# Graph attention: leaky_relu formed on VectorE, one exponential per tile

### Which function is being tuned?

```python
def _L1_gnn_ref(x, a, w, a_src, a_dst):          # x: 8 x 1024 x 128, a: 1024 x 1024
    h = jnp.einsum('bnf,fo->bno', x, w)
    e_src = jnp.einsum('bno,o->bn', h, a_src)
    e_dst = jnp.einsum('bno,o->bn', h, a_dst)
    e = jax.nn.leaky_relu(e_src[:, :, None] + e_dst[:, None, :], negative_slope=0.2)
    e = jnp.where((a > 0)[None, :, :], e, -jnp.inf)
    alpha = jax.nn.softmax(e, axis=-1)
    return jnp.einsum('bij,bjo->bio', alpha, h)
```

### What was edited?

For each tile VectorE first forms max(d + 0.8 s, 0.2 d) from two rows d and 0.2 d (leaky), where the source score is scaled by 0.8 through its weight; this is leaky_relu of s + d less 0.2 s, which is constant along a row. A second pass subtracts it from the mask with the row minimum (score), and ScalarE takes one exponential with scale -1, the minimum as bias and the row sum. GpSimd's pair_coefficients, e2 and the maximum pass are gone. The transpose waits for the exponential, and the wait for the buffer's earlier transpose (p_tr) moves from score to leaky. In the lists of steps the leaky passes stand as shown; ScalarE's list has one exponential wherever it had two, and the drain is changed likewise.

```diff
-            @for_batches
-            def pair_coefficients(b, p):
-
-                cols = slice(2 * p, 2 * p + 2)
-                base = COEF_STEPS * b + PAIR_STEPS * p
-                t0, t1, t2, t3, m = (ct[:, k, cols] for k in range(5))
-                wait(pool, scored, T * b + 2 * p + 2)
-                wait(pool, s_ready, b + 1)
-                wait(pool, exps, T * (b - 1) + 2 * p + 2)
-                wait(pool, coef_step, base)
-                nc.gpsimd.tensor_tensor(t0, s_col[:, cols], dm[:, cols], ALU.add).then_inc(coef_step, 1)
-                pool.wait_ge(coef_step, base + 1)
-                nc.gpsimd.tensor_tensor(t2, t0, slopes[:, cols], ALU.mult).then_inc(coef_step, 1)
-                nc.gpsimd.tensor_scalar(t1, t0, 0.0, 1.0 - SLOPE, ALU.max, ALU.mult).then_inc(coef_step, 1)
-                pool.wait_ge(coef_step, base + 3)
-                nc.gpsimd.tensor_tensor(m, t1, t2, ALU.add).then_inc(coef_step, 1)
-                nc.gpsimd.tensor_tensor(t3, s_col[:, cols], slopes[:, cols], ALU.mult).then_inc(coef_step, 1)
-                pool.wait_ge(coef_step, base + 5)
-                nc.gpsimd.tensor_tensor(b1[:, cols], s_col[:, cols], m, ALU.subtract).then_inc(coef_step, 1)
-                nc.gpsimd.tensor_tensor(b2[:, cols], t3, m, ALU.subtract).then_inc(coef_step, 1)
 
             @for_batches
             def u2_low(b):
...
             @for_batches
             def spread_d(b, h):
-                wait(act, scored, T * b)
+                wait(act, leaky_done, T * b)
                 k, n = side(f"D{h}", b)
                 act.wait_ge(side_full[k], n + 1)
+                nc.scalar.activation(d2_row[:, h * HALF:(h + 1) * HALF], side_bank[k][:, :], ACT.Copy, scale=SLOPE)
                 nc.scalar.activation(d_row[:, h * HALF:(h + 1) * HALF], side_bank[k][:, :],
                                      ACT.Copy).then_inc(side_free[k], 1)
 
             @for_batches
-            def exponentials(b, i):
-
-                n = T * b + i
-                wait(act, coef_step, COEF_STEPS * b + PAIR_STEPS * (i // 2 + 1))
-                wait(act, p_max, n - 1)
-                nc.scalar.activation(e2[:, i % 2, :], tm[:, i % 4, :], ACT.Exp,
-                                     bias=b2[:, i:i + 1], scale=SLOPE).then_inc(e2_done, 1)
-                act.wait_ge(e2_done, n + 1)
-                nc.scalar.activation(tm[:, i % 4, :], tm[:, i % 4, :], ACT.Exp,
-                                     bias=b1[:, i:i + 1]).then_inc(exps, 1)
+            def exponential(b, i):
+
+                wait(act, scored, T * b + i + 1)
+                if i == 0:
+                    wait(act, rinv_done, b)
+                nc.scalar.activation(tm[:, i % 4, :], tm[:, i % 4, :], ACT.Exp, bias=dm[:, i:i + 1], scale=-1.0,
+                                     accum_out=rsum[:, i:i + 1]).then_inc(exps, 1)
 
...
-                w_step(nc.vector.tensor_tensor_reduce(junk[:, 0, :], w_stage[:, 1, :], w_stage[:, 2, :], 1.0, 0.0,
+                w_step(nc.vector.tensor_tensor_reduce(junk[:, 0, :], w_stage[:, 1, :], w_stage[:, 2, :], 1.0 - SLOPE, 0.0,
...
             @for_batches
-            def score(b, i):
-
-                wait(dve, *drained("D1", b))
+            def leaky(b, i):
+
+                if i == 0:
+                    wait(dve, *drained("D0", b))
+                    wait(dve, *drained("D1", b))
+                    wait(dve, s_ready, b + 1)
                 wait(dve, p_tr, T * b + i - 3)
                 if known(b) and b == 0 and i == 2:
                     wait(dve, *drained("L0w1", 1))
+                nc.vector.scalar_tensor_tensor(out=tm[:, i % 4, :], in0=d_row[:, :], scalar=s_col[:, i:i + 1],
+                                               in1=d2_row[:, :], op0=ALU.add, op1=ALU.max).then_inc(leaky_done, 1)
+
+            @for_batches
+            def score(b, i):
+
+                wait(dve, leaky_done, T * b + i + 1)
+                wait(dve, exps, T * (b - 1) + i + 1)
                 nc.vector.memset(wait_cell[:, i % 4:i % 4 + 1], 0.0)
-                nc.vector.tensor_tensor_reduce(tm[:, i % 4, :], mask[:, i, :], d_row[:, :], 1.0, -3.4e38,
-                                               ALU.add, ALU.max, dm[:, i:i + 1]).then_inc(scored, 1)
-
-            @for_batches
-            def maximum(b, i):
-
-                if i == 0:
-                    wait(dve, rinv_done, b)
-                wait(dve, exps, T * b + i + 1)
-                nc.vector.scalar_tensor_tensor(out=tm[:, i % 4, :], in0=tm[:, i % 4, :], scalar=1.0,
-                                               in1=e2[:, i % 2, :], op0=ALU.mult, op1=ALU.max,
-                                               accum_out=rsum[:, i:i + 1]).then_inc(p_max, 1)
+                nc.vector.tensor_tensor_reduce(tm[:, i % 4, :], mask[:, i, :], tm[:, i % 4, :], -1.0, 3.4e38,
+                                               ALU.add, ALU.min, dm[:, i:i + 1]).then_inc(scored, 1)
 
             @for_batches
             def pt_low(b, i):
...
             def copy_s(b):
                 wait(dve, *drained("h1_2", b))
-                wait(dve, coef_step, COEF_STEPS * b)
                 nc.vector.tensor_copy(s_col[:, :], h1s[:, :, C]).then_inc(s_ready, 1)
 
             @for_batches
             def invert_sums(b):
-                wait(dve, p_max, T * (b + 1))
+                wait(dve, exps, T * (b + 1))
...
                 copy_s(0)
+                leaky(0, 0)
+                leaky(0, 1)
                 score(0, 0)
+                leaky(0, 2)
                 score(0, 1)
+                leaky(0, 3)
                 score(0, 2)
-                maximum(0, 0)
 
             def iteration(t):
                 score(t, 3)
                 pt_low(t - 1, 7)
-                maximum(t, 1)
+                leaky(t, 4)
                 split_g(t + 2)
                 evacuate_lo(t + 1, "hT", 0, u_hi, u_lo, t_hi)
                 score(t, 4)
                 evacuate_lo(t + 1, "hT", 1, u_hi, u_lo, t_hi)
                 pt_low(t, 0)
-                maximum(t, 2)
+                leaky(t, 5)
                 score(t, 5)
-                maximum(t, 3)
                 residual1(t - 1, 0)
                 evacuate_lo(t + 2, "L0p", 0, ot_hi, ot_lo, o0_hi)
                 pt_low(t, 1)
                 residual1(t - 1, 1)
                 norm_stats(t - 1, 2)
-                maximum(t, 4)
                 evacuate_lo(t + 2, "L0p", 1, ot_hi, ot_lo, o0_hi)
                 residual0(t + 2, 0)
+                leaky(t, 6)
                 score(t, 6)
                 residual0(t + 2, 1)
+                leaky(t, 7)
                 score(t, 7)
                 norm_stats(t + 2, 1)
                 pt_low(t, 2)
-                maximum(t, 5)
                 pt_low(t, 3)
                 split_u2(t - 1)
                 node_scores(t - 1, 0)
+                copy_s(t + 1)
+                leaky(t + 1, 0)
+                leaky(t + 1, 1)
                 score(t + 1, 0)
-                maximum(t, 6)
-                maximum(t, 7)
                 score(t + 1, 1)
-                copy_s(t + 1)
                 combine_moments(t - 1)
                 invert_sums(t)
                 pt_low(t, 4)
@@ -1234,44 +1198,42 @@
                 pt_low(t, 5)
                 evacuate_lo(t - 1, "L2p", 0, ot_hi, ot_lo, o2_hi)
                 node_scores(t - 1, 1)
-                maximum(t + 1, 0)
+                leaky(t + 1, 2)
                 add_hw(t - 1)
                 evacuate_lo(t - 1, "L2p", 1, ot_hi, ot_lo, o2_hi)
                 residual2(t - 1, 0)
                 score(t + 1, 2)
                 residual2(t - 1, 1)
+                leaky(t + 1, 3)
                 pt_low(t, 6)
...
             @for_batches
             def turn_p(b, i):
                 n = T * b + i
-                wait(pe, p_max, n + 1)
+                wait(pe, exps, n + 1)
                 wait(pe, p_lo, n - 1)
```

More of the change, by code:

```diff
@@ L185, in build @@
         h1_lo = sb("h1_lo", [P, N], f32r)
-        e2 = sb("e2", [P, 2, N])
+        d2_row = sb("d2_row", [P, N])
+        prod = sb("prod", [P, N])
         tm = sb("tm", [P, 4, N])
@@ L195, in build @@
         s_col = sb("s_col", [P, T])
[L196 to L199, removed]
         d_raw = sb("d_raw", [P, T])
@@ L266, in build @@
         s_ready = sem("s_ready")
-        scored, coef_step, exps = sem("scored"), sem("coef_step"), sem("exps")
-        e2_done = sem("e2_done")
-        p_max, p_tr, p_hi, p_lo = sem("p_max"), sem("p_tr"), sem("p_hi"), sem("p_lo")
+        leaky_done, scored, exps = sem("leaky_done"), sem("scored"), sem("exps")
+        p_tr, p_hi, p_lo = sem("p_tr"), sem("p_hi"), sem("p_lo")
         pv_done, av_read, rinv_done = sem("pv_done"), sem("av_read"), sem("rinv_done")
@@ L286, in build @@
         LN_STEPS = [11, 10, 10]
-        PAIR_STEPS = 7
-        COEF_STEPS = PAIR_STEPS * PAIRS
         def norm_coefficients(eng, s, l, rs, n_b, stats_sem, have, step_sem, base, scale_col,
@@ L451, in _ @@
```

(54 more changed lines are left out.)

### Where does the old version spend its time?

How to read it: one execution, slowest core, us unless ns; L and a number is a source line. 1 busy time by engine, 2 the same in 40 slices (tenths; PEclk the granted TensorE clock), 3 DMA queues, 4 the chain that set the end, 5 groups by cost and what they waited for, 6 DMA issues and landing times.

```text
span 889.8 us, 13444 instructions
## 1 busy us (share of the span) xinstructions
PE 806.0 (91%) x4513; PEld 699.9 (79%) x4513; DVE 563.4 (63%) x1499; ACT 446.2 (50%) x778; POOL 297.4 (33%) x610
## 2 busy tenths in 40 slices
PE   5596597999999999999978779899999999999998
PEld 4485497978988888889777768688888888888886
DVE  5433669899998988998997987862232453222211
ACT  6423679577776865766676656751121453011100
POOL 2451346565646465655253246410010210000000
PEclk9995698999999989989999979999999999999999
DMA  7010020101100110010010121003000010000011
GB/s 262 1 48 24 1 72 1 49 1 48 49 29 20 47 47 21 27 48 24 1 48 1 69 92 52 1 1 119 1 1 0 25 37 24 13 0 1 1 48 47
DMA packets 24022, 31.10 MB, mean 35 GB/s; under 512 B 1312, under 2 KB 18720, under 8 KB 23968
## 3 DMA queue, kind: packets, MB, share of 16 engines
q1 hardware_dynamic: 23968, 30.41, 9.9%
HBM read 17.83 MB, written 12.58 MB: 34 GB/s over the span
## 4 chain that ended last, share of the span: by engine, by line
PE 63%; DVE 14%; issue 11%; POOL 5%; ACT 4%; DMA 1%; SPq 1%; DVEq 0%; ACTq 0%; POOLq 0%
PE tr L1580 29%; PE side L1406 5%; PE side L1399 5%; PE side L1408 5%; PE tr L1370 3%; DVE junk L1076 3%; ACT hn L627 3%; PE pv_bank L1492 3%; DVE tm L1016 2%; PE side L1421 2%; PE side L1423 2%; PE side L1422 2%; DVE pt_lo L1025 2%; DVE st L948 2%; DVE xb L1104 1%
## 5 line engine op out<-in xcount | busy, mean ns | idle before, releaser
L1580 PE MATMUL tr<-uu_hi,at_lo 128*128 128x512 f32 x384 | 149.8, 390 | 0.0
L1580 PE MATMUL tr<-uu_lo,at_hi 128*128 128x512 f32 x384 | 149.5, 389 | 0.0
L1580 PE MATMUL tr<-uu_hi,at_hi 128*128 128x512 f32 x384 | 149.4, 389 | 0.0
L741 ACT ACTIVATE uu_hi<-v 128x512 fp32r<-128x512 f32 x32 | 20.2, 631 | 154.5 <-DVE v L1165 154.5
L1007 DVE CUSTOM_DVE_ANT_0 tm<-mask,d_row 128x1024 f32<-128x1024 bf16 x64 | 89.1, 1395 | 1.3 <-issue 1.3
L1165 DVE TENSOR_TENSOR v<-tr,v 128x512 f32<-128x512 f32 x32 | 22.1, 691 | 104.2 <-PE tr L1580 104.2
L1016 DVE SCALAR_TENSOR_TENSOR tm<-tm,e 128x1024 f32<-128x1024 f32 x64 | 80.0, 1259 | 7.9 <-ACT tm L677 7.7
L1580 PEld LDWEIGHTS tr<-uu_lo,at_hi 128*128 128x128 f32 x384 | 72.1, 188 | 15.0
L1580 PEld LDWEIGHTS tr<-uu_hi,at_lo 128*128 128x128 f32 x384 | 72.1, 188 | 14.9
L1580 PEld LDWEIGHTS tr<-uu_hi,at_hi 128*128 128x128 f32 x384 | 72.1, 188 | 14.8
L1370 PE MATMUL tr<-ident,tm 128*128 128x128 f32 x512 | 73.2, 290 | 9.1 <-DVE tm L1016 5.1
(11 more groups left out here) (181 smaller groups left out, 2043.4 us busy)
## 6 DMA issues: line engine op xcount, KB each, us to landing
a_nat<-in_adj SPq DMA_DIRECT2D x8, 512.0 KB, 8.4
x_scratch<-xa SPq DMA_DIRECT2D x8, 512.0 KB, 4.7
xb<-x_scratch SPq DMA_DIRECT2D x8, 512.0 KB, 3.3
x_scratch<-xb SPq DMA_DIRECT2D x8, 512.0 KB, 2.6
xg<-x_scratch SPq DMA_DIRECT2D x8, 512.0 KB, 5.8
out<-xg SPq DMA_DIRECT2D x16, 256.0 KB, 2.3
xc<-in_x SPq DMA_DIRECT2D x7, 512.0 KB, 3.9
tm<-in_x SPq DMA_DIRECT2D x1, 512.0 KB, 9.9
```

The source lines that it names most:

```text
L1580: last = nc.tensor.matmul(ring[n % 4][:, :], w[:, j, i * P:(i + 1) * P], m[:, j, :], start=(j == 0 and w is at_lo), stop=(j == T - 1 and m ...
```

### How long did it take before?

| | before |
|---|---|
| median of 3 runs | 888.74 us (888.08 to 892.94) |
| span of the profiled execution | 889.8 us |
| TensorE matmul busy | 806.0 us (91%) |
| VectorE busy | 563.4 us (63%) |
| ScalarE busy | 446.2 us (50%) |
| GpSimd busy | 297.4 us (33%) |
| 235 to 310 us: TensorE, VectorE, ScalarE, GpSimd busy of 75 | 71.22, 70.42, 56.23, 41.55 us |

### Did it help?

The edit cost 4.9% of the run time.

| | before | after |
|---|---|---|
| median | 890.84 us (4 runs, 888.08 to 896.81) | 934.55 us (4 runs, 932.79 to 939.98) |
| ratio to before | | 1.049, 95% interval 1.043 to 1.055 |
| span of the profiled execution | 889.8 us | 938.1 us |
| VectorE busy | 563.4 us | 569.0 us |
| ScalarE busy | 446.2 us | 386.4 us |

The kernel became 4.9% slower, 43.7 us by the medians, although ScalarE lost 59.8 us and GpSimd 64.0 us of work. VectorE works 5.6 us more. The last layer is untouched: from 680 us on before, and from 728 us on after, TensorE is busy for 206.36 of 209 and 206.70 of 210 us.

What follows compares the result with a forecast made beforehand. TensorE and VectorE were taken to hold each other in lockstep, about 61 us a batch. New waits of up to 4.5 us times seven batches, 32 us, less a quarter, gave 24 us, 913 us; predicted 912 us, range 896 to 926.

Steps and rivals of the forecast that it cites:

- no direct saving is on the path: ScalarE loses some 8 us a batch and GpSimd its small chain, but both have slack, so nothing is saved directly.
- the passes cost the same: On VectorE each tile still costs two passes of about 1.2 us, forming leaky_relu taking the place of the maximum.
- the wait of tile 2's first pass for the transpose of tile 6: Where maximum(t+1,0) stood, leaky(t+1,2) waits for a transpose, making the eviction and TensorE 2.5 us late a batch.
- tile 4's first pass waits for the transpose of tile 0: leaky(t,4) waits 2.8 us, less 0.72 of VectorE idle: 2.0 us more before the eviction the next propagation needs.
- 4.5 us times seven batches: Both VectorE waits together delay TensorE by up to 4.5 us a batch, 32 us over seven batches.
- a quarter off: Cut from 32 to 24 us for removed passes elsewhere, ScalarE's earlier evictions, and the first and last batch.
- ScalarE's earlier evictions: ScalarE's lighter load brings its evictions forward, one of three reasons for cutting 32 us to 24.
- The rival reading: Follow-up runs' rival: the two passes, their lengths and both standing ahead of the exponential cost the time; no chance given.

### Why the prediction had the wait right and the sum wrong

The main cause of the slowdown is a buffer wait that moved to an earlier place in VectorE's fixed order. The first of the two new passes writes a score buffer and must wait for TensorE's transpose of the tile four places earlier, and behind it stand evictions that TensorE itself waits for. VectorE waited 29.0 us for those transposes. With the first pass of three of the eight tiles writing a scratch row instead, and the same 64 passes, that wait fell to 2.0 us and the kernel from 934.55 to 901.25 us: 33.3 of the 43.7 us. In the profiles TensorE then idled 24.1 us less over seven batches, and the same matmuls took 15.4 us less, at a granted clock of 0.95 where it had been 0.92. Three such waits put alone into the old kernel took it from 890.02 to 928.9 us.

- The prediction said that no direct saving is on the path. No run shows one. ScalarE's busy time fell by 59.8 us and GpSimd's by 64.0 us, and the kernel became slower; with the waits gone it still took 1.1% more than the kernel before.
- It said that the passes cost the same. Nearly: the maximum took 1218 ns at the median and an accumulator read of 82, the new first pass 1280 and no such read. VectorE was busy for 5.6 us more in all.
- It said that the wait of tile 2's first pass for the transpose of tile 6 makes TensorE late by the whole 2.5 us a batch. It held: TensorE's idle time before the second half of the third layer's row products grew from 1.57 to 4.17 us, by 2.60, though in six batches and not in seven. The Trainium skill, in "Perfetto Trace Analysis", section "Optimization Strategy", says that the same gap repeating on the engine that should be saturated can mean too few buffers for the next tile. The trace agrees: the gap was 4.17 us at its longest and 25.0 us in six, and another buffer took it back to 1.6 at the longest. The old order had the same four buffers and a gap of 1.57, so the place of the wait counts as well.
- It said that tile 4's first pass waits for the transpose of tile 0, 2.0 us before the next propagation. This step failed. That pass waited in three batches only, 0.50 us at most. In its place tile 3's first pass, which the prediction left out, waited 1.04 to 1.89 us for the transpose of tile 7 in six batches. In the batch looked at, TensorE's idle time of 0.16 us became 1.57, and 0.83 us appeared at a product just before, 2.2 together; that this is close to 2.0 is luck. Mended together, the waits of tiles 3 and 4 gave back 8.7 us of TensorE's idle time, not seven times 2.0.
- It summed 4.5 us times seven batches to 32 us and took a quarter off, 24 us. The idle time that came back without the waits was 24.1 us, but not for the reasons given for the quarter: it is 16.1 us in six batches from tile 2 and the 8.7 us from tiles 3 and 4. Of the reasons, ScalarE's earlier evictions are contradicted: they came when TensorE's matmuls were done, not when ScalarE was free (it idled 92.0 us for them between 120 and 600 us).
- The step that made the sum too small is what it put at nothing: it priced the waits as idle time only, and TensorE's own matmuls as unchanged. Over the seven batches 2492 matmuls took 391.5 us where 2493 had taken 376.2, 15.3 us more, at a granted clock of 0.92 against 0.95. The time went back to 376.1 us when the waits were taken away and grew to 385.1 us when the waits were put into the old kernel. Without the 15.3 us the kernel would have ended near 919 us, close to the 912 forecast; that is an estimate from one pair of executions, the changed kernel's being its slowest.
- A second term was missing: with the waits gone the kernel still took 901.25 us against 890.02. The profiles show 5.9 us more idle time of TensorE over the seven batches, and the first reciprocal 3.3 us later. One pass more than before stands between the halves of a residual that TensorE waits for, a wait of 0.7 to 0.9 us a batch that went when the pass was moved. TensorE's wait for an eviction of the next propagation was 5.7 us in all against 3.2. Its wait for the moments grew from 0.95 to 1.48 us in the batch looked at, with VectorE idle for 0.69 us on a normalised tile of ScalarE just before it. Moving the passes of two tiles on top of the scratch row brought the ratio to the kernel before from 1.0107 to 1.0041, but not TensorE's idle time, 43.6 us after 42.3. The cause of this rest stays open; ScalarE's two added copies a batch, one of which stands ahead of that normalised tile, are a candidate that no run isolated.

The rival reading, that passes or the order of pass and exponential cost the time, is ruled out for the main part by two kernels: the same passes without the waits, and the old passes with the waits. A lower clock that has nothing to do with the waits is not supported either. The granted clock over the seven batches was 0.92 in both kernels that had all the waits, the changed one and the old one with the waits added, and 0.95 in the old kernel and in the changed one with the waits of three tiles taken away. That is one profiled execution of each.

### What carries over to other kernels?

When a step in an engine's fixed order is replaced by one that writes a ring buffer, look up when that buffer comes free at the new place, not only how long the step takes: an equal pass can bring a wait with it, and everything behind it is late. If the first of two passes needs no lasting result, let it write a scratch row and keep the buffer wait at the second pass. Price such a wait in each batch in which it can occur, look at the passes next to it too, and do not take the idle time for the whole cost: here 24.1 us of idle time came with 15.4 us in which the same matmuls ran longer. Less work on engines that idle gave nothing back here.

### What was not expected of the hardware?

The two stalls added up. Taking away the wait of one tile gave back 16.1 us of TensorE's idle time, taking away those of two others 8.7 us, and all three together 24.1 us.

What a wait costs in clock was not the same each time. In the kernel before, the window 319 to 327 us, after 1.57 us of idle time of TensorE, had a granted clock of 0.57, most of it at the lower of the two levels (1.2 GHz, 2.4 is the other). After 4.17 us of it the window 347 to 351 us of the changed kernel had 0.61, and 351 to 357 us had 0.97 again:

```profile
319.00:327.00 8.00, 7.20 (x35) 7.23 (x36) 6.30 (x12) 4.61 (x7) 0.85 (x6) 0.57 0.16 66
```

```profile
347.00:351.00 4.00, 3.67 (x20) 3.71 (x21) 2.62 (x6) 0.00 (x0) 0.00 (x0) 0.61 0.00 0
351.00:357.00 6.00, 5.17 (x44) 4.93 (x43) 5.14 (x7) 5.14 (x12) 0.00 (x0) 0.97 0.49 175
```

Two batches earlier it was the other way. After 1.49 us of idle time at the same place the kernel before stayed at 1.00, and after 4.17 us the changed kernel fell to 0.66 for 10 us:

```profile
201.00:211.00 10.00, 10.00 (x90) 10.00 (x91) 9.69 (x16) 8.90 (x16) 4.46 (x8) 1.00 0.29 107
```

```profile
211.00:221.00 10.00, 9.83 (x59) 9.86 (x60) 7.07 (x12) 4.61 (x11) 0.00 (x0) 0.66 0.29 105
```

So one batch does not show what the clock does to a kernel; the sum over all of them says more. Among executions of one kernel the mean clock over the whole run did not order the times: the kernel before ran in 887.34 us at 0.942 and in 895.2 us at 0.948.
